# A fused recurrent and feed-forward layer on 8 cores: order of the projections at the change of phases, and statistics of the last tile

## The edit

At the change of phases chunk 0's r projection stands ahead of the last out projection, and the two exchange buffers: chunk 0's gate goes to `ob`, the last o to `rf`. Mixing r for chunk 0 goes ahead of the last chunk's multiplication on VectorE. Chunk 0's value projection is split in two halves of four weight blocks each, so that the second weight transfer is waited for between them; the scale of chunk 1 (`q_scale(1)`) is issued after that transfer on GpSimd. For the last tile of the kernel the mean and variance are worked out on VectorE (GpSimd does the power alone), and the norm, the addition and the store are done in two halves of 512 features.

```diff
+        def rf_of(c):
+            return rf if c >= 1 else obf
...
             def store_o(c):
                 on.wait_ge("oe", SUB * (c + 1))
-                sp.dma_start(rows(y_h, c), ob[:, :, :]).then_inc(S["sto"], 16)
+                src = ob[:, :, :] if c < LAST else rf.rearrange("p (s d) -> p s d", s=SUB)
+                sp.dma_start(rows(y_h, c), src).then_inc(S["sto"], 16)
...
# GpSimd
                     weight("fr", "w_fr")
-                    q_scale(1)
                     on.wait_ge("hs", 8 * NCH)
                     weight_fv(fvb, 4, "w_fvb")
+                    q_scale(1)
...
-            ln4_rstd(LAST, 3)
+            on.wait_ge("rs4v", 3)
+            g.tensor_tensor(rs4[:, NT - 1:NT], tmp[:, 3, NT - 1:NT], mhalf[:, 0:1], ALU.pow
+                            ).then_inc(S["rs4"], 1)
...
# TensorE
+                on.wait_ge("w_fr", 16)
+                on.wait_ge("xr", c + 1)
+                for j in range(8):
+                    on.wait_ge("rl", 4 * c + j // 2 + 1)
+                    token_group(xr_of[c % 2], fr, "pf", j)
                 if c == 0:
                     on.wait_ge("hb", 2 * NCH)
                     for j in range(8):
-                        on.wait_ge("rl", j // 2 + 1)
+                        on.wait_ge("sgf", j // 2 + 1)
                         token_group(hb, ow, "po", j)
-                on.wait_ge("w_fr", 16)
-                on.wait_ge("xr", c + 1)
-                for j in range(8):
-                    if c == 0:
+
+                    on.wait_ge("w_fva", 16)
+                    on.wait_ge("ka", 2)
+                    for j in range(8):
                         on.wait_ge("oe", SUB * LAST + j // 2 + 1)
-                    else:
-                        on.wait_ge("rl", 4 * c + j // 2 + 1)
-                    token_group(xr_of[c % 2], fr, "pf", j)
-                on.wait_ge("w_fva", 16)
-                on.wait_ge("w_fvb", 16)
-                on.wait_ge("ka", 2 * (c + 1))
-                for j in range(8):
-                    on.wait_ge("sgf", 4 * c + j // 2 + 1)
-                    token_group(ka, fv, "pv", j)
+                        fv_half(0, j, 0)
+                    on.wait_ge("w_fvb", 16)
+                    for j in range(8):
+                        fv_half(0, j, 1).then_inc(S["pv"], 1)
+                else:
...
# ScalarE
             def evict_o(c, s):
                 on.wait_ge("po", 8 * c + 2 * s + 2)
-                if c >= 1:
+                if c == LAST:
+                    on.wait_ge("po", 8 * NCH)
+                elif c >= 1:
                     on.wait_ge("sto", 16 * c)
...
                 if c == 0:
-                    relu(0, 0)
-                    relu(0, 1)
+                    for h in range(4):
+                        relu(0, h)
+                    sig_f(0, 0)
                     cast_h(LAST, 0)
-                    relu(0, 2)
+                    sig_f(0, 1)
                     cast_h(LAST, 1)
-                    relu(0, 3)
                     for s in range(SUB):
                         square_q(1, s)
-                    evict_o(LAST, 0)
-                    evict_o(LAST, 1)
-                    evict_o(LAST, 2)
-                    square_x2(1, 0)
-                    square_x2(1, 1)
-                    evict_o(LAST, 3)
-                    square_x2(1, 2)
-                    square_x2(1, 3)
-                    square_o(2, 0)
-                    sig_f(0, 0)
-                    square_o(2, 1)
-                    sig_f(0, 1)
-                    square_o(2, 2)
-                    square_o(2, 3)
                     sig_f(0, 2)
+                    sig_f(0, 3)
+                    for s in range(SUB):
+                        square_x2(1, s)
+                    for s in range(SUB):
+                        evict_o(LAST, s)
+                    for s in range(SUB):
+                        square_o(2, s)
                     square_q(2, 0)
...
# VectorE
                 min_s(c, 1)
+            mix_r(0)
+            halo_f(0)
             for hf in range(2):
                 mul_u(LAST, hf)
...
-            for s in range(SUB):
-                add_y(LAST, s)
+            i = NT - 1
+            on.wait_ge("v", 8 * NCH)
+            v.tensor_scalar(tmp[:, 1, i:NT], va[:, i:NT, 0], va[:, i, 1:2], -1.0 / D, ALU.add, ALU.mult
+                            ).then_inc(S["rs4v"], 1)
+            add_y(LAST, 0)
+            add_y(LAST, 1)
+            on.wait_ge("sv", NT)
...
+            on.wait_ge("rs4", NT)
+            v.scalar_tensor_tensor(nb4[:, i:NT], tmp[:, 1, i:NT], rs4[:, i:NT], kmq[:, i:NT],
+                                   ALU.mult, ALU.subtract).then_inc(S["rs4v"], 1)
+            add_y(LAST, 2)
+            for half in range(2):
+                cols = slice(half * 512, (half + 1) * 512)
+                on.wait_ge("n4", NT + half)
+                v.tensor_tensor(vout[:, 3, cols], vout[:, 3, cols], X[LAST % 3][:, 3, cols], ALU.add
+                                ).then_inc(S["y"], 1)
```

More of the change, by code:

```diff
@@ L52 @@
     "x2", "n3", "dd", "xkm", "xk", "xrm", "xr", "fh", "ka", "v", "y",
-    "gst", "rs1", "hl1", "kq", "rs3", "rs4",
+    "gst", "rs1", "hl1", "kq", "rs3", "rs4", "rs4v",
 ) + tuple("lX%d%d" % (b, s) for b in range(3) for s in range(4)) + (
@@ L133, in build_nc @@
         rf = bass.AP(w_c, 0, [[KC * D, 128], [1, KC * D]]).bitcast(F32)
+        obf = bass.AP(ob, 0, [[SUB * D, 128], [1, SUB * D]])
+        def rf_of(c):
+            return rf if c >= 1 else obf
         fva = bass.AP(diag, 0, [[32 * 128, 128], [D, 4], [1, D]])
@@ L250, in sync_program @@
                 for s in range(SUB):
+                    if c == NCH and s == SUB - 1:
+                        break
                     on.wait_ge("y", SUB * (c - 1) + s + 1)
@@ L256, in sync_program @@
                     load_q(c + 3)
+            for half in range(2):
+                cols = slice(half * 512, (half + 1) * 512)
+                on.wait_ge("y", NT + half)
+                sp.dma_start(rows(y_h, LAST, 3)[:, cols], vout[:, 3, cols]).then_inc(S["sty3"], 16)
             for s in range(SUB):
-                on.wait_ge("sty%d" % s, 16 * NCH)
+                on.wait_ge("sty%d" % s, 16 * (NCH + (s == SUB - 1)))
         def gpsimd_program(g):
@@ L435, in token_group, with fv_half @@
                 mm.then_inc(S[sem], 1)
+            def fv_half(c, j, h):
+                s, half = j // 2, j % 2
+                for k in range(4 * h, 4 * h + 4):
+                    mm = pe.matmul(bank(j), ka[:, k, s * 128:(s + 1) * 128],
+                                   fv(k)[:, half * 512:(half + 1) * 512],
+                                   start=(k == 0), stop=(k == KC - 1))
+                return mm
             def ow(k):
@@ L514, in tensor_program @@
                     for j in range(8):
-                        on.wait_ge("rl", j // 2 + 1)
+                        on.wait_ge("sgf", j // 2 + 1)
                         token_group(hb, ow, "po", j)
-                on.wait_ge("w_fr", 16)
-                on.wait_ge("xr", c + 1)
-                for j in range(8):
-                    if c == 0:
+                    on.wait_ge("w_fva", 16)
+                    on.wait_ge("ka", 2)
+                    for j in range(8):
                         on.wait_ge("oe", SUB * LAST + j // 2 + 1)
-                    else:
-                        on.wait_ge("rl", 4 * c + j // 2 + 1)
-                    token_group(xr_of[c % 2], fr, "pf", j)
-                on.wait_ge("w_fva", 16)
-                on.wait_ge("w_fvb", 16)
-                on.wait_ge("ka", 2 * (c + 1))
-                for j in range(8):
-                    on.wait_ge("sgf", 4 * c + j // 2 + 1)
-                    token_group(ka, fv, "pv", j)
+                        fv_half(0, j, 0)
[3 more added lines that the diff above has]
+                else:
+                    on.wait_ge("ka", 2 * (c + 1))
+                    for j in range(8):
+                        on.wait_ge("sgf", 4 * c + j // 2 + 1)
+                        token_group(ka, fv, "pv", j)
         def scalar_program(a):
@@ L535, in scalar_program, with square @@
             junk_of = {"n": 0, 0: None, 1: None}
-            def square(src, acc, sem, n):
+            def square(src, acc, sem, n, scale=1.0):
                 i = junk_of["n"] % 2
@@ L543, in square @@
                 junk_of["n"] += 1
-                a.activation(junk[i][:, 0:src.free_size()], src, AF.Square, bias=0.0, scale=1.0,
+                a.activation(junk[i][:, 0:src.free_size()], src, AF.Square, bias=0.0, scale=scale,
                              accum_out=acc).then_inc(S[sem], 1)
@@ L599, in evict_o @@
                 on.wait_ge("po", 8 * c + 2 * s + 2)
-                if c >= 1:
+                if c == LAST:
+                    on.wait_ge("po", 8 * NCH)
+                elif c >= 1:
                     on.wait_ge("sto", 16 * c)
-                a.activation(ob[:, s, :], pair(2 * s), AF.Copy, bias=0.0, scale=1.0
```

(68 more changed lines are left out.)

## What the kernel has to compute

```python
x = x + layernorm(attn(layernorm(x)))
x = x + layernorm(ffn(layernorm(x)))

# attn
x_conv = causal_depthwise_conv(x, taps=4)
r, i = sigmoid(x_conv @ Wr.T + br), sigmoid(x_conv @ Wi.T + bi)
a = sigmoid(log_a) ** (8 * r)
h = scan(a, sqrt(1 - a*a) * (i * x_conv))     # h[t] = a[t] h[t-1] + b[t]
return rmsnorm(h @ out_w.T)

# ffn, x_prev = x shifted by one token
xr = mu_r * x + (1 - mu_r) * x_prev
xk = mu_k * x + (1 - mu_k) * x_prev
return sigmoid(xr @ W_r) * (square(relu(xk @ W_k)) @ W_v)
```

## The kernel as it stood

| | |
|---|---|
| time, median of 3 | 821.54 us (819.92 to 873.3) |
| the profiled execution | 823.01 us, span 821.5 us (slowest core, core 4) |
| spans of the 8 cores | 812.9 to 821.5 us |
| TensorE matmul busy | 747.4 us, 91% |
| VectorE / ScalarE / GpSimd busy | 631.2 / 565.6 / 223.7 us |
| mean granted clock of TensorE | core 4 0.924, core 5 0.930, the others 0.953 to 0.970 |
| chain that ended last | PE 50%, DVE 20%, issue 14%, ACT 8%, DMA 4%, POOL 3% |

### Its profile

One profiled execution on the slowest core, in us unless ns is written; L12 is line 12 of the kernel. 1 busy time (PEld: TensorE's weight loads), 2 busy tenths in 40 slices (PEclk: granted clock), 3 DMA queues, 4 the chain that ended last, 5 costly groups with the idle time before them and its releaser, 6 DMA issues.

```text
span 821.5 us, 12423 instructions; the slowest of 8 cores (812.9 to 821.5 us)
## 1 busy us (share of the span) xinstructions
PE 747.4 (91%) x3680; PEld 335.3 (41%) x3744; DVE 631.2 (77%) x921; ACT 565.6 (69%) x793; POOL 223.7 (27%) x429
## 2 busy tenths in 40 slices
PE   5797989898999979998985999999999999899993
PEld 5343434343444434443432444444444444344441
DVE  5658997979899997977968598686859688686624
ACT  4568787797977799697965647485664757563533
POOL 3001010010101003001002148365455738452504
PEclk7899999999999999998987888888889999999997
DMA  8998409056260734549955846447373746605102
GB/s 175 201 190 181 101 2 256 1 172 188 63 194 0 216 41 146 111 129 194 163 153 183 181 150 164 172 133 226 103 205 104 144 164 154 206 6 150 70 34 103
DMA packets 94707, 113.58 MB, mean 138 GB/s; under 512 B 65840, under 2 KB 69936, under 8 KB 94640
## 3 DMA queue, kind: packets, MB, share of 16 engines
q1 hardware_dynamic: 86304, 100.20, 43.7%
q0 software_dynamic: 8336, 12.58, 10.5%
HBM read 76.06 MB, written 33.55 MB: 133 GB/s over the span
## 4 chain that ended last, share of the span: by engine, by line
PE 50%; DVE 20%; issue 14%; ACT 8%; DMA 4%; POOL 3%; DVEq 1%; POOLq 0%; ACTq 0%; SPq 0%
PE PS L432 34%; PE PS L509 11%; DVE gb L876 8%; PE PS L405 4%; DMA w_b<-wi 3%; DVE dq L845 3%; ACT dq L588 2%; DVE bnst L812 2%; DVE ub L837 2%; DVE r L831 2%; ACT gb L580 1%; POOL tmp L270 1%; ACT junk L544 1%; POOL rs L270 1%; DVE tb L855 1%
## 5 line engine op out<-in xcount | busy, mean ns | idle before, releaser
L432 PE MATMUL PS<-w_c,hb 128*128 128x512 bf16 x497 | 116.6, 393 | 17.2 <-ACT hb L595 9.1
L509 PE MATMUL PS<-xc,w_a 128*128 128x512 bf16 x502 | 122.6, 407 | 4.7 <-DVE xc L928 4.0
L405 PE MATMUL PS<-xc,w_a 128*128 128x512 bf16 x502 | 115.3, 389 | 8.0 <-ACT xc L567 7.6
L405 PE MATMUL PS<-xc,w_b 128*128 128x512 bf16 x504 | 114.2, 386 | 5.6 <-ACT r L552 4.9
L837 DVE TENSOR_TENSOR_SCAN ub<-r,ub,lcol 128x512 f32<-128x512 bf16 x64 | 82.2, 1284 | 7.5 <-DVE r L831 1.7
L432 PEld LDWEIGHTS PS<-w_c,hb 128*128 128x128 bf16 x512 | 50.6, 100 | 83.3 <-issue 32.5
L509 PEld LDWEIGHTS PS<-xc,w_a 128*128 128x128 bf16 x512 | 52.7, 103 | 73.5 <-issue 37.3
L405 PEld LDWEIGHTS PS<-xc,w_a 128*128 128x128 bf16 x512 | 50.9, 100 | 71.1 <-issue 14.1
L544 ACT ACTIVATE junk<-ob 128x1024 bf16<-128x1024 f32 x32 | 33.5, 1047 | 66.3 <-DVE ob L970 66.2
L405 PEld LDWEIGHTS PS<-xc,w_b 128*128 128x128 bf16 x512 | 50.3, 99 | 68.9 <-issue 11.2
L281 POOL TENSOR_SCALAR tmp<-mv 128x2 f32<-128x2 f32 x16 | 8.0, 501 | 257.5 <-DVE mv L815 257.5
(11 more groups left out here) (113 smaller groups left out, 1211.9 us busy)
## 6 DMA issues: line engine op xcount, KB each, us to landing
xin<-x SPq DMA_DIRECT2D x44, 512.0 KB, 7.2
y<-ob SPq DMA_DIRECT2D x8, 2048.0 KB, 12.1
qt<-y SPq DMA_DIRECT2D x32, 512.0 KB, 4.5
y<-ob SPq DMA_DIRECT2D x32, 512.0 KB, 3.7
ub<-x SPq DMA_DIRECT2D x12, 512.0 KB, 7.4
gb<-x SPq DMA_DIRECT2D x8, 512.0 KB, 7.5
w_a<-wr POOLq DMA_DIRECT2D x2, 1024.0 KB, 20.6
w_b<-wi POOLq DMA_DIRECT2D x2, 1024.0 KB, 30.4
```

What stands on the lines that cost most here:

```text
L405: mm = pe.matmul(bank(m), wsb[name][:, k, m * 128:(m + 1) * 128], xc[:, k, :], start=(k == 0), stop=(k == KC - 1))
L432: mm = pe.matmul(bank(j), act[:, k, s * 128:(s + 1) * 128], rhs(k)[:, half * 512:(half + 1) * 512], start=(k == 0), stop=(k == KC - 1))
L509: mm = pe.matmul(bank(m), wsb["fk"][:, k, m * 128:(m + 1) * 128], xk[:, k, :], start=(k == 0), stop=(k == KC - 1))
```

## Measured

Run time went down by 0.6%.

The kernel after takes 815.65 us (median of 6 runs), the kernel before 821.13 us: ratio 0.994, interval 0.9923 to 0.9958. The forecast was 814.5 us, range 807 to 820.5. Medians are over all runs; the ratios, and the counts of cores and mean spans further down, leave out executions in which one whole die was disturbed (without them the medians are 815.35 and 820.5 us). The profiled execution took 815.08 us, its spans run from 805.8 to 813.5 us.

What follows compares the result with a forecast made beforehand. TensorE was taken to bound core 4, full at clock 0.81, but to stand still at the change of phases. 821.5 - 4.5 (hole) - 2.3 (end) = 814.7 us; predicted 814.5 us, range 807 to 820.5.

Steps and rivals of the forecast that it cites:

- The hole, on cores at full clock: At the change of phases, the r projection fills TensorE's wait for the last scan's cast: 6 to 8 us gained.
- 9 us saved: TensorE's wait of 9.06 us before the last out projection goes, as the r projection fills it.
- 1.1 us paid: New wait: the first eviction, some 1.1 us, begins only after the whole out projection, and the value projection waits for it.
- VectorE in the way at chunk 1's key projection: That projection needs the value banks evicted; VectorE begins this at 487.61 us, so not all of 8 us counts.
- The hole, on cores at granted clock 0.81: Same change of phases on core 4, where TensorE was full (47.74 of 48 us): 4 to 5 us gained.
- The end: Last square to last addition: short operations on VectorE and half-row stores should take 2.3 us off.
- The sum: For core 4, at clock 0.81: 821.5 - 4.5 - 2.3 = 814.7 us.
- The way to lose: Closing the hole keeps core 4's clock 0.81 for another 160 us: about 30 us more, 845 us; slower by over 2%: 0.04.
- the 6.6 us that core 0 stood: Core 0 at 0.96 had only 41.40 us of work in 48 and waited for VectorE's chain before chunk 1's key projection.

## Looking back

### Why the prediction was right, and where its reasons were not

The main cause of the gain is the new order of the projections at the change of phases. TensorE used to stand 9.06 us there (core 4; 8.9 to 10.2 us on the eight cores), waiting for the cast of the last scan. With chunk 0's r projection in that place the wait is gone, and a core at full clock gets from the start of chunk 0's key projection, where the second phase begins, to its last eviction in 384.0 us and no longer 390.2. The new end gives 2 us more. With the end alone the kernel took 819.14 us against 820.96; with the change of phases alone 817.25; with both 815.65 against 821.13. The change of phases was tried as a whole: what the split value projection or the later scale of chunk 1 gives by itself was not measured.

**The hole, on cores at full clock.** Forecast were 9 us saved, 1.1 us paid for the eviction that waits for the whole out projection, VectorE in the way at chunk 1's key projection, and 6 to 8 us of gain. All three terms are in the trace: 9.06 us gone, 1.26 us paid, 7.05 us of wait for VectorE's evictions. But they leave 0.75 us; the forecast did not name what makes up the rest. Chunk 1's key projection had waited for VectorE before, too, 2.0 us in the mean of the six cores at full clock. And behind the old pause TensorE restarted at granted clock 0.50 (core 0, 440 to 444 us), so that the out projection took 16.2 us on these cores, where it takes 14.0 without the pause. From chunk 0's to chunk 1's key projection, waits of 9.5 and 2.0 us became 1.3 and 7.1, and 2.2 us of slow matmuls went: 5.4 us (71.5 to 66.1 us). Up to the last eviction it is 6.2 us.

**The hole, on cores at granted clock 0.81.** Some cores run at 0.81 for part of the second phase and have a mean of 0.923 to 0.935; they are called low cores here. For them the forecast was 4 to 5 us, since VectorE began its evictions only some 4 us before TensorE reached chunk 1's key projection, and its chain was taken to move by little. That term was sized too small: measured from the start of chunk 0's key projection, the first eviction came 8.1 us sooner (72.9 to 64.8 us). The way from chunk 0's to chunk 1's key projection fell from 76.8 us (414.73 to 491.50, core 4) to 65.6 (415.40 to 481.01, core 6), 11.2 us. On TensorE's side most of it is the clock: core 4 was at 0.81 from about 447 us, and its three projections from 440.32 to 491.50 took 51.2 us; core 6 was still at 1.00, and the same three took 41.8 without their wait of 1.26 us. 4.8 us were given back later: from chunk 1's key projection to the last eviction it is 317.4 us before and 322.1 after. After, the low clock begins only there, with its whole length still to come (a reading of the windows, not tried by itself). Up to the last eviction 6.4 us were left, 5.9 in the mean of the two such cores of each profile.

**The end.** Forecast 2.3 us; from the last eviction to the end of the span 12.6 us became 10.3, and alone it measured 1.8 us (ratio 0.9976).

**The sum.** 4.5 + 2.3 = 6.8 us were forecast for the slowest core, taken to be one at 0.81 both before and after. Where that holds, in the two profiled executions, the gain was larger than forecast: 8.0 us of span (821.5 to 813.5). In the times it was smaller, about 5 us (ratio 0.994). The step that failed is that the same kind of core sets the end in both kernels. Before, low clock was rare: 2 of 96 cores in the runs on one chip, and in 11 of their 12 executions the slowest core was one at full clock; the profile from which the forecast was made, with two low cores of eight, was not typical of these. After, 20 of 40 cores ran low, the slowest core of each execution was one of them, and such a core ended at 813.0 us on average against 808.5 for the others. In executions on one chip where no core was low with either kernel, the mean span fell from 816.7 to 808.4 us, and the time from 821.4 to 813.32, 8 us. So two errors of opposite sign met: the gain of a core was put too low, and the slowest core before was taken for a low one. The sum also starts from a span and is read as a time; that cost nothing only because the span of 821.5 us and the median time of 821.54 happened to agree. That 814.5 us came so near to 815.65 is in part luck.

**The way to lose.** Forecast as a way to end slower was that closing the hole keeps the clock at 0.81 for another 160 us, for about 30 us more. The low clock did cost something, but by another way and 4.6 us instead of 30. Its stretch is no longer than before, some 160 us (from about 447 to 609 us on core 4 before, from about 487 to 648 on core 6 after); more cores have it. And it is cheap, since a core at full clock waits for ScalarE to empty banks anyway: 17 to 22 us over the phase, against 1 to 4 us on a low core. The forecast had put the 6.6 us that core 0 stood in 48 us of the kernel before down to VectorE's chain; the trace puts all of them down to ScalarE.

**The wait for VectorE is not what is left to gain.** With VectorE's evictions of chunk 0's value banks put ahead of its mixing of chunk 1's r, this wait fell from 7.1 to 2.2 us, and the way to the last eviction stayed at 383.6 us against 384.0; with TensorE made to pause 7.3 us again in that kernel the time was 811.98 us on one chip and 811.9 on another. TensorE's waits for ScalarE at the key banks take up what it saves earlier: 18.1 us became 22.9 as the one wait fell by 4.9.

**Open.** That low cores come with the new order is shown on one chip, side by side: 26 of 40 with the change of phases alone, 2 of 96 with the kernel before, 0 of 88 with the end alone, 0 of 24 with VectorE's evictions put first. It is not so everywhere: on another chip the whole change had 0 of 32. What in the order sets it off isn't shown. The kernel with VectorE's evictions first and a pause of 7.3 us had none among 64, but on two chips, and on one of these the whole change had none either; on the other it was not run.

### What to carry to other kernels

Moving independent work into a hole of the bounding engine pays only until the next engine's order binds, so look for the first wait behind the hole and for the one that takes up slack over the whole phase; here the second was the one that counted. Compare kernels by the spans of the cores at the same granted clock, not by the slowest core alone: 8 us of gain looked like 5 because the slowest core was another kind of core. Short chains of tiny operations at the very end are worth spreading over the engines that are idle there: 2 us for one tile's statistics, norm and store in halves, which were not measured apart.

### What the runs showed of the hardware

A third level of TensorE's clock. After a pause, two cores come back from the same low clock and then part. Windows of the kernel after, TensorE alone (stretch, length, busy time and instructions, granted clock, DMA share, GB/s), core 0, then core 6:

```profile
478.00:480.00 2.00, 0.00 (x0) 0.50 0.00 0
480.00:482.00 2.00, 1.72 (x5) 0.50 0.01 4
486.00:488.00 2.00, 2.00 (x10) 0.95 0.80 246
488.00:490.00 2.00, 2.00 (x11) 1.00 0.78 203
496.00:498.00 2.00, 1.84 (x10) 1.00 0.62 115
```

```profile
479.00:481.00 2.00, 0.00 (x0) 0.50 0.00 0
481.00:483.00 2.00, 1.99 (x5) 0.50 0.01 4
485.00:487.00 2.00, 2.00 (x11) 1.00 0.73 193
487.00:489.00 2.00, 2.00 (x10) 0.85 0.86 207
489.00:491.00 2.00, 2.00 (x10) 0.81 0.81 234
497.00:499.00 2.00, 2.00 (x9) 0.81 0.72 133
```

Both stood still, came back at 0.50 (1.2 GHz) and rose to 1.00 (2.4 GHz); core 0 stayed there (1.00 from 492 to 540 us). Core 6, busy without a gap, fell to 0.81 between 487 and 489 us and held it until about 648. The Trainium skill, "TensorE: Matmul & The Clock Gate", Part 1 (The HAM clock gate), tells of a peak-current limiter that takes a whole die to 13/16 of the clock when several of its cores run dense matmuls and holds it while the load lasts. The level agrees (0.81); whether it is this limiter no run here shows. The reach does not agree: low cores come in pairs here, 0 and 1, 2 and 3, 4 and 5 or 6 and 7, and the other pair of the die can be at full clock in the same run (cores 6 and 7 at a mean of 0.928 and 0.934, cores 4 and 5 at 0.964 and 0.959). Nor does the level last with the load: core 6 is back at 1.00 from 700 to 780 us with TensorE busy 79.47 of 80 us.

GpSimd's tiny operations depend on what VectorE does: 1.90 and 1.28 us for 128x4 elements while VectorE multiplies bf16 tensors (the end of a mix, then the squares of the keys), 0.20 and 0.19 us when VectorE waits. The first of them ends at 447.20 us, VectorE's multiplication under way when it began at 447.14. The Trainium skill, "SBUF — State Buffer", Terms, names a port pair that the two engines share and hold for a whole instruction; these rows agree.
